# One gathered tile in 56 fetched row by row from SP and ACT, in two layers of a graph network

**Profiler page.** One profiled execution on the slowest core, in us unless ns is written; L12 is line 12 of the kernel. 1 busy time (PEld: TensorE's weight loads), 2 busy tenths in 40 slices (PEclk: granted clock), 3 DMA queues, 4 the chain that ended last, 5 costly groups with the idle time before them and its releaser, 6 DMA issues.

```text
span 8313.8 us, 172228 instructions
## 1 busy us (share of the span) xinstructions
PE 6105.9 (73%) x30456; PEld 5010.3 (60%) x30456; DVE 3861.9 (46%) x16201; ACT 1747.7 (21%) x5956; POOL 6157.0 (74%) x6470
## 2 busy tenths in 40 slices
PE   5777777777666666666656666666668999999999
PEld 4666666666555555555544444444447888888887
DVE  7777777777633333333333333333333444444444
ACT  5333333333200000000001100110112222222222
POOL 6777777777477777777767777777776777777776
PEclk6555555555555555555555555555555555555555
DMA  4222222222322222222222222222222222222222
GB/s 115 68 68 68 68 67 68 68 68 68 84 64 63 63 63 63 63 63 63 63 60 70 70 70 70 70 70 70 70 70 72 79 80 79 80 79 79 80 79 72
DMA packets 547141, 592.02 MB, mean 71 GB/s; under 512 B 251107, under 2 KB 428249, under 8 KB 546490
## 3 DMA queue, kind: packets, MB, share of 16 engines
q0 software_dynamic: 206336, 422.99, 18.5%
q1 hardware_dynamic: 243194, 117.02, 5.7%
q10 hardware_dynamic: 96960, 46.41, 2.2%
HBM read 524.38 MB, written 61.32 MB: 70 GB/s over the span
## 4 chain that ended last, share of the span: by engine, by line
POOL 40%; PE 29%; issue 18%; DVE 6%; DMA 3%; DVEq 2%; ACT 1%; POOLq 1%; SPq 1%; ACTq 0%
POOL ring L982 40%; PE bank L1374 29%; DMA ring<-h_table,idx 2%; DVEq L297 1%; DVE U L527 1%; DVE U L526 1%; ACT U L1248 0%; SPq L995 0%; DVE U L552 0%; POOLq L279 0%; DMA U<-u_table 0%; DVE U L656 0%; DVE U L550 0%; DVEq L361 0%; POOLq L280 0%
## 5 line engine op out<-in xcount | busy, mean ns | idle before, releaser
L982 POOL DMA_INDIRECT ring<-h_table,idx x4836 | 4614.1, 954 | 1565.2 <-issue 1515.2
L1374 PE MATMUL bank<-S,ring 128*128 128x32 f32 x12896 | 3076.0, 403 | 530.2 <-DMA ring<-h_table,idx 349.2
L1374 PEld LDWEIGHTS bank<-S,ring 128*128 128x128 f32 x12896 | 2870.1, 328 | 859.2 <-issue 799.3
L982 POOL DMA_INDIRECT ring<-a_table,idx x1612 | 1532.4, 951 | 515.0 <-issue 513.5
L1294 ACT ACTIVATE U<-U,eps_c 64x1 f32<-64x1 f32 x606 | 178.3, 294 | 3576.3 <-DVE U L807 3570.4
L1374 PE MATMUL bank<-S,CD 64*128 64x128 f32 x3224 | 834.7, 437 | 10.5 <-DMA S<-b_table 8.5
L1374 PE MATMUL bank<-S,ones 128*1 128x32 f32 x3224 | 235.6, 237 | 771.9 <-DMA ring<-h_table,idx 742.3
L1374 PEld LDWEIGHTS bank<-S,CD 64*128 64x128 f32 x3224 | 717.0, 325 | 90.2 <-issue 76.9
L1248 ACT ACTIVATE U<-U 128x139 f32<-128x139 f32 x1612 | 492.6, 307 | 826.9 <-DVE U L527 815.1
L1374 PEld LDWEIGHTS bank<-S,ones 128*1 128x1 f32 x3224 | 173.7, 101 | 814.9 <-issue 814.7
L488 DVE TENSOR_TENSOR S<-iota,dloc 128x128 f32<-128x128 f32 (+1 forms) x1612 | 469.2, 291 | 317.8 <-issue 302.3
(11 more groups left out here) (216 smaller groups left out, 6659.5 us busy)
## 6 DMA issues: line engine op xcount, KB each, us to landing
ring<-h_table,idx POOLq DMA_INDIRECT x4836
CD<-in_ea_rows SPq DMA_DIRECT2D x403, 64.0 KB
ring<-a_table,idx POOLq DMA_INDIRECT x1612
U<-u_table SPq DMA_DIRECT2D x1209, 8.7 KB
xh_table<-U ACTq DMA_DIRECT2D x202, 64.0 KB
U<-xh_table SPq DMA_DIRECT2D x202, 64.0 KB
U<-in_ea_cols SPq DMA_DIRECT2D x58, 154.0 KB
ea_rows<-in_ea_cols SPq DMA_DIRECT2D x58, 154.0 KB
```

The costliest lines, as they stand in the source:

```text
L982: g.indirect_dma_start(out=ring[:, c, j, :], out_offset=None, in_=tables[l][:, :], in_offset=bass.IndirectOffsetOnAxis(ap=idx[:, p, k:k + ...
L1374: return nc.tensor.matmul(to, l_, r_, start=start, stop=stop)
```

**Timings so far.**

| | before |
|---|---|
| time, median of 3 | 8313.14 us |
| profiled execution: its time, its span | 8315.6 us, 8313.8 us |
| GpSimd busy over the span | 6157.0 us (74%) |
| TensorE busy, weight loads | 6105.9 us (73%), 5010.3 us (60%) |
| VectorE busy, ACT busy | 3861.9 us (46%), 1747.7 us (21%) |
| 3000 to 3200 us (layer 2): GpSimd, TensorE, VectorE, ACT busy | 151.24, 121.60, 64.76, 15.74 us |
| 5000 to 5200 us (layer 3): GpSimd, TensorE, VectorE, ACT busy | 151.24, 127.72, 67.32, 19.78 us |
| granted TensorE clock in both | 0.50 |
| mean busy share of the DMA engines in both | 0.23, 0.26 |

**Task.**

```
h = relu(layernorm(x))
layer 1: x += batchnorm(relu(attention(h, edge_attr_10) + h @ Wskip.T + bskip))
layer 2: x += h @ W_self + b_self + (segment_sum(h[src], dst) / max(deg, 1)) @ W_neigh
layer 3: f = 0.95 * segment_sum(h[src] * edge_weight, dst)
         x += ((h + 2 * f) / 2 + 0.05 * h) @ W + b
layer 4: m = relu([h[src], h[dst], edge_attr_32] @ W1.T + b1) @ W2.T + b2
         y = h + relu(segment_sum(m, dst) @ Wu.T + bu);  x += layernorm(y) * gamma + beta
```

**Change tried.** In layers 2 and 3 the fourth tile of the seventh group of every body but the first is left out of the gathers. Its 128 rows are fetched by single transfers of 512 bytes, whose addresses come from registers: 96 by SP, sixteen in each of six places between its other loads, and 32 by ACT, eight in each of four node blocks. The indices are brought to one partition ahead of each body. SP's two loads of indices are no longer next to each other. The last gather of a layer fetches only the rows that exist. Short form of the diff:

```diff
+ROWS, RC, RJ = (1, 2), 6, 3
+SP_ROWS, ACT_ROWS = 16, 8
+SP_SLOTS, ACT_SLOTS = range(0, 6), range(2, 6)
+ACT_FROM = SP_ROWS * len(SP_SLOTS)
+assert ACT_FROM + ACT_ROWS * len(ACT_SLOTS) == P
+LAST = E - (NBR * TB - 1) * P
+assert 1 < LAST <= P
...
+        row_i = sb("row_i", [1, 2, P], i32)
...
+        def landed(l, c, i, last=0):
+
+            def tiles(k, runs):
+                if isinstance(runs, int) and runs == 0:
+                    return 0
+                return (TB - 1) * runs + 1 if k in ROWS and c == RC else TB * runs
+            return 16 * (sum(tiles(k, FULL + (c < REST)) for k in range(l)) + tiles(l, i + (1 - last)))
+
+        def row_indices(eng, name, k, n, at):
+
+            with nc.allow_non_contiguous_dma(reason="a tile's indices to one partition"):
+                eng.dma_start(row_i[0:1, k, at.start:at.stop], d["src_cols"][at.start:at.stop, bass.ds((n * BODY + RC) * TB + RJ, 1)].rearrange(
+                    "p a -> a p")).then_inc(row_idx[name], 16)
+
+        def fetch_rows(eng, k, l, at):
+
+            eng.sem_inc(s_junk["loads" if k == 0 else "act"], 1)
+            _, regs = nc.values_load_multi_w_load_instructions(
+                row_i[0:1, k, at.start:at.stop], engines=(eng.engine,), min_val=0, max_val=N - 1,
+                skip_runtime_bounds_check_because="a source is a node, as it is for the indirect gathers")
+            for r, reg in zip(at, regs):
+                eng.dma_start(ring[r:r + 1, RC, RJ, :], tables[l][bass.ds(reg, 1), :]).then_inc(rows_landed[l], 16)
...
-                        eng.wait_ge(gathered[c], 16 * TB * uses(3, c, i))
+                        eng.wait_ge(gathered[c], landed(3, c, i))
...
                     when(mm[l], after(i * BODY + c - BODY + 1), eng, "pool")
                     for j in range(TB):
+                        if l in ROWS and (c, j) == (RC, RJ) and not (isinstance(i, int) and i == 0):
+                            continue
                         k = (c % PIECE) * TB + j
+                        n = LAST if isinstance(i, int) and (i, c, j) == (FULL, REST - 1, TB - 1) else P
                         g.indirect_dma_start(
-                            out=ring[:, c, j, :], out_offset=None, in_=tables[l][:, :],
-                            in_offset=bass.IndirectOffsetOnAxis(ap=idx[:, p, k:k + 1], axis=0)).then_inc(gathered[c], 16)
-
-                with eng.Fori(0, FULL) as i:
+                            out=ring[0:n, c, j, :], out_offset=None, in_=tables[l][:, :],
+                            in_offset=bass.IndirectOffsetOnAxis(ap=idx[0:n, p, k:k + 1], axis=0)).then_inc(gathered[c], 16)
+
+                if l in ROWS:
+                    for c in range(BODY):
+                        gather(0, c)
+                with eng.Fori(l in ROWS, FULL) as i:
                     for c in range(BODY):
                         gather(i, c)
                 for c in range(REST):
...
-                        eng.wait_ge(gathered[c], 16 * TB * (uses(l, c, i) - 1))
+                        eng.wait_ge(gathered[c], landed(l, c, i, 1))
...
+                def layer12(l, i, ks, following):
+                    for slot in range(SLOTS):
+                        if slot % 5 == 0 and not (isinstance(i, int) and i == 0):
+                            indices12(l, i, slot // 5)
+                        if FEW_ and slot < ks:
                             rows_in(l, i * SLOTS + slot, slot)
+                        if slot not in SP_SLOTS or isinstance(i, int) and i == 0:
+                            continue
+                        if slot == SP_SLOTS[0]:
+                            eng.wait_ge(row_idx["sp"], 16 * ((l - ROWS[0]) * FULL + i + 1))
+                            eng.wait_ge(mm[l], after(i * BODY + RC - BODY + 1))
+                        fetch_rows(eng, 0, l, range((slot - SP_SLOTS[0]) * SP_ROWS, (slot - SP_SLOTS[0] + 1) * SP_ROWS))
+                    if following:
+                        row_indices(eng, "sp", 0, i + 1, sp_rows)
...
                 for l in (1, 2):
-                    layer12(l, 0, 0)
-                    if l == 2:
+                    if l == 1:
+                        eng.wait_ge(h_stored, 16 * 2 * NC)
+                    else:
+                        for p in range(2):
+                            indices12(2, 0, p)
                         eng.wait_ge(tables_ready, 1)
-                    if FEW_:
-                        for slot in range(SLOTS):
-                            rows_in(l, slot, slot)
+                    layer12(l, 0, SLOTS, True)
                     with eng.Fori(1, FULL) as i:
-                        layer12(l, i, SLOTS)
-                    layer12(l, FULL, FN_FEW - FULL * SLOTS)
+                        layer12(l, i, SLOTS, True)
+                    layer12(l, FULL, FN_FEW - FULL * SLOTS, False)
...
-                def finish(l, k, slot, base=None):
...
@@ -1308,25 +1364,46 @@
                     if l == 1:
                         put(h2_table[at, :], h, m["out"])
                         put(x2_table[at, :], fx[:, b, :], m["out"])
+                        meanwhile()
                         return
                     eng.wait_ge(m["xb"], k + 1)
                     put(xh_table[at, :], fxh[:, b, :], m["out"])
                     when(m["T"], k + 1, eng, "act")
                     a.copy(fhT[:, slot, :], bank[2 + slot % 2][:, 0:FW]).then_inc(m["hT"], 1)
+                    meanwhile()
                     eng.wait_ge(m["ab"], k + 1)
...
+                act_rows = range(ACT_FROM, P)
+
+                def fetch(l, i, slots):
+
+                    for slot in slots:
+                        if slot == ACT_SLOTS[0]:
+                            when(row_idx["act"], 16 * ((l - ROWS[0]) * FULL + i + 1), eng, "act")
+                            when(mm[l], after(i * BODY + RC - BODY + 1), eng, "act")
+                        at = ACT_FROM + (slot - ACT_SLOTS[0]) * ACT_ROWS
+                        fetch_rows(eng, 1, l, range(at, at + ACT_ROWS))
+
                 for l in (1, 2):
+                    if l == 1:
+                        eng.wait_ge(h_stored, 16 * 2 * NC)
                     if FEW_:
                         def several(i, count):
                             for slot in range(count):
-                                finish(l, i * SLOTS + slot, slot)
+                                some = (slot,) if count == SLOTS and slot in ACT_SLOTS else ()
+                                finish(l, i * SLOTS + slot, slot, meanwhile=lambda: fetch(l, i + 1, some))
+                                if count == SLOTS and slot == 0:
+                                    row_indices(eng, "act", 1, i + 1, act_rows)
                         several(0, SLOTS)
...
-                            when(gathered[c], 16 * TB * uses(l, c, i), eng, "pe")
+                            when(gathered[c], landed(l, c, i), eng, "pe")
+                            if c == RC and not (isinstance(i, int) and i == 0):
+                                when(rows_landed[l], 16 * (P * i + 1), eng, "pe")
                             sums(l, i, c, onehot[l], ring, S, (lambda j: (ones[:, 0:1], S)) if l == 1 else None)
```

More of the change, by code:

```diff
@@ L256, in program @@
         gathered = [sem(f"gathered{b}") for b in range(BODY)]
+        row_idx = {n: sem("row_idx_" + n) for n in ("sp", "act")}
+        rows_landed = {l: sem(f"rows_landed{l}") for l in ROWS}
         ea_in = [sem(f"ea_in{k}") for k in range(2)]
@@ L1003, in load_x @@
                     load(wide(to)[0:height(c1 - 1), t0:t1, :], by_chunk(d["x"], t0, t1), x_in[k])
+            eng.sem_inc(row_idx["sp"], 16)
             one = lambda a: a.rearrange("(a n) -> a n", a=1)
@@ L1129, in run @@
                 eng.wait_ge(p_stored, 16 * NC)
[L1131 to L1134, removed]
-                        if l == 2:
-                            if not (isinstance(i, int) and i == 0):
-                                eng.wait_ge(onehot[2], after((2 * i + p - 1) * PIECE))
-                            load(wr[:, p, :], d["weight_cols"][:, bass.ds((2 * i + p) * ST, ST)], wt_in[p])
-                    if FEW_:
-                        for slot in range(ks):
-                            rows_in(l, i * SLOTS + slot, slot)
@@ L1143, in run, with indices12 @@
-                for l in (1, 2):
-                    layer12(l, 0, 0)
-                    if l == 2:
+                def indices12(l, i, p):
+                    load_idx(l, i, p)
+                    if l == 2:
+                        if not (isinstance(i, int) and i == 0):
+                            eng.wait_ge(onehot[2], after((2 * i + p - 1) * PIECE))
+                        load(wr[:, p, :], d["weight_cols"][:, bass.ds((2 * i + p) * ST, ST)], wt_in[p])
+                sp_rows = range(0, ACT_FROM)
@@ L1146, in run @@
+                for l in (1, 2):
+                    if l == 1:
[3 more added lines that the diff above has]
+                            indices12(2, 0, p)
                         eng.wait_ge(tables_ready, 1)
```

(13 more changed lines are left out.)

**Predicted.** The prediction took GpSimd's gathers to bound layers 2 and 3: 56 gathers at 1.25 us save 70 us, a few us of it given back at the seams, giving 8,246 us, range 8,237 to 8,370.

**After the run.** The kernel now needs 0.91% less time.

The kernel after takes 8235.99 us (median of 4 runs, 8233.78 to 8237.16), the kernel before in the same runs 8311.27 us: a ratio of 0.9909, 95% interval 0.9897 to 0.9921, 75 us less. The profiled execution of after has a span of 8235.2 us, 78.6 us less than the 8313.8 us of before.

What follows compares the result with a forecast made beforehand.

Steps and rivals of the forecast that it cites:

- The main cause: Layers 2 and 3, GpSimd's gather stream: 56 gathers fewer at 1.25 us each save 70 us.
- SP and ACT hold the rows beside their work: Row transfers, 96 a body on SP and 32 on ACT: 43 to 58 us on SP, close but fitting; ACT has time to spare.
- Some us are given back at the seams: Seams between layers: a few us of the 70 us saved are given back.
- SP has 0.65 us for a row: SP, each body: rows must fit into about 69 us less some 6 us for other loads, 0.65 us a row.
- The price of a row: SP's single-row transfers, sixteen registers loaded together: estimated 0.45 to 0.6 us a row.
- The way to slower: SP, no overlap of loads and addresses: 0.8 us a row, 83 us a body, about 9,040 us; slower overall: 0.28.
- The prediction's figure for 0.67 us a row: SP's rows in the slower case: at 0.67 us a row the kernel would take about 8,350 us.

**Why the prediction was right about the cause and wrong by a little on the size.**

The prediction was that GpSimd, at 1.25 us a gather, sets the pace of layers 2 and 3, that 56 gathers fewer save 70 us, that SP and ACT hold the single rows beside their work, and that a few of the 70 us come back at the seams between layers: 8,246 us, 8,237 to 8,370. It came out at 8235.99 us, 1 us below the range, and 75.3 us below the kernel before.

- **The main cause: 56 gathers left GpSimd's stream at 1.25 us each.** Right. The gathers of layers 2 and 3 keep their pace and each layer's stream is 35.9 us shorter (2016.30 to 1980.44 us in layer 2, 2022.33 to 1986.48 in layer 3). With that tile gathered again, the single rows left out and the rest of the change kept, the kernel took 8308.65 us; with the rows left out and the tile not gathered it took 8236.88 us. The 56 gathers are thus worth 71.8 us, nearly all of the 75 gained.
- **SP and ACT hold the rows beside their work.** Right. With the rows not fetched at all, the time was 8236.88 us, beside 8235.99 us with them.
- **Some us are given back at the seams.** This is the step that failed: the term had the wrong sign. The forecast gave back some 3 us of the 70 and rested on no row for it. In the traces the pause of GpSimd between layers 2 and 3 went from 20.40 to 17.38 us and the next from 24.95 to 23.34 us, 4.6 us gained. The diff held two things for which the prediction had no term. The last gather of a layer fetches 42 rows, not 128; with 128 again, the product behind it starts 0.7 us later at the end of layer 2 and 0.8 us later at the end of layer 3. And layer 3 begins with an unrolled body: in the traces of kernels where it does, the first pause is 2.3 us shorter still. These 2.3 us lie between ACT's signal that the rows are stored and GpSimd's first gather, 3.19 us before and 0.95 after; that the unrolling itself saves them is not shown. Of the second pause's 1.6 us some 0.8 stay open too. Together with 71.7 us of the streams that makes 76.3 of the 78.6 us between the two profiled spans; 2.5 us of the rest lie ahead of layer 2, where executions differ by 5 us anyway. That the result fell just outside the range, and not just inside, is luck: the 1 us is less than the kernel before's own median moved from three runs (8313.14 us, from which the forecast was made) to four (8311.27 us).
- **SP has 0.65 us for a row, as its other loads take some 6 us a body.** The price of a row was right, the room was not: the prediction read 16 us of issuing a body from the trace and then counted 6. With its register load a row takes 0.48 us (39.8 us of issues and 5.9 us of register loads for 96), within the forecast 0.45 to 0.6. But SP's other work is 20 us a body: seven loads for node blocks with their register loads, the indices, and 3 us from the last load of a body to the first of the next. 46 + 20 = 66 of 68.8 us: the change fits by under 3 us, where the prediction's two figures gave it 5 to 20. By these rows the room is (68.8 - 20) / 96, about 0.51 us a row, which lies inside the forecast 0.45 to 0.6; so that it fits was in part luck.
- **The way to slower, a body that waits for SP's rows, exists close by.** With 120 rows on SP, for 96, the kernel took 8787.75 us: a body took 78.4 us, GpSimd stood still for 10 us of it and TensorE for 20 us. The time expected of that kernel before it ran, 8,540 to 8,590 us, was too low for the same reason: the room was 2.7 us and not 5, and 24 rows cost 12.3 us. The prediction's figure for 0.67 us a row, 8,350 us, is not what its own terms give: 96 x 0.67 + 6 is 70.3 us a body, 0.3 us over 70, or some 8,330 us.

The Trainium skill, page "GPSIMD Engine Reference", section "8. Key points", says of GpSimd: "Use for indirect/gather DMAs (only option) and partition-axis reductions." In this case's traces every indirect transfer of these layers is indeed GpSimd's; but SP and ACT did the work of 56 gathers by 7,168 plain transfers with addresses from registers. By an estimate from the 0.48 us of a row on SP, 128 rows cost 61 us of a queue's time, beside 1.25 us on GpSimd, so that it pays only on time that is otherwise idle.

**What to carry to other kernels.**

Where one engine's stream of equal instructions sets the pace, as here, each that is moved to an idle issuer gives back its full period, 1.25 us in this kernel, until the issuer is full; then the loss is steep, 9.6 us a body when SP got 24 rows more. Measure the room of a queue that issues from a body in which it doesn't wait, with its register loads and the turn of its loop, and not from the length of its issues. Read the diff for its small parts too: a loss at the seams that no row shows was forecast, and a gain of 4.6 us came.

**What the runs showed of the hardware.**

- From one single row of 512 bytes to the next SP takes 0.41 us (6.4 to 6.8 us for sixteen). The issue of the transfer itself is 225 ns of that (median of 5,376), less than the 0.33 to 0.38 us of a load of indices for 128 partitions; the rest goes to register instructions and the pauses between them. The load of sixteen registers ahead of the rows takes 0.98 us, that of twenty 1.21 us.
- From the last issue of a body on SP to the first of the next there are 3.2 us in which SP waits for no event. The same load of indices in the middle of the body follows its forerunner by 0.5 us (3077.91 to 3078.40 in the kernel with 120 rows). So the turn of this loop, with over 120 transfers in its body, takes about 2.7 us; 2.47 us of it are one gap between two instructions of the loop's own line (3093.86 to 3096.32), in which the trace shows nothing. The queue that the profile calls instruction moved 5.07 MB before and 7.31 MB after, and 5.08 MB with the rows left out; whether that is what SP waits for was not tried. The Trainium skill, page "Advanced Engine Details and Errata", section "Control Flow Timing", gives 51 ns for a branch and 108 ns for one with a comparison. The measured turn, about 2.7 us, is far longer.
- The 2.3 us that layer 3 saves at its start are not explained. In before, GpSimd has ACT's signal at 4216.07 us and starts its first gather at 4219.26 us, 3.19 us later; 2.49 us of this are a gap in which it waits for nothing that the trace shows. In after, where the first body is unrolled, it is 0.95 us (4176.90 to 4177.85), and 0.98 us with the tile gathered again. But at the start of layer 4, which is a loop in both kernels, it is 1.14 us before and 1.15 us after. So a loop at the start of a layer doesn't bring this gap every time, and why it stands at layer 3 of before stays open.
